# Cross-attention: order of the stages on ScalarE and TensorE within a step

## The edit

On ScalarE the part-0 exponential of the next item moves behind both copies of turned probabilities and behind the copy of `oT`; the part-1 exponential moves from the end of a step to the head of the following one (its offset becomes 0, so it handles the same item). On TensorE `values` and `output` change places. No instruction is added or removed.

```diff
-            stages = [(-1, copy_mixT), (0, lambda item: copy_probsT(0, item)), (2, copy_xnT),
-                      (1, lambda item: exponentials(0, item)), (0, lambda item: copy_probsT(1, item)),
-                      (1, lambda item: exponentials(1, item)), (-1, copy_oT), (2, copy_qT)]
+            stages = [(-1, copy_mixT), (0, lambda item: exponentials(1, item)), (0, lambda item: copy_probsT(0, item)),
+                      (2, copy_xnT), (0, lambda item: copy_probsT(1, item)), (-1, copy_oT),
+                      (1, lambda item: exponentials(0, item)), (2, copy_qT)]
...
-                     (0, lambda item: turn_probs(1, item)), (-1, turn_o), (2, queries), (-1, output), (0, values))
+                     (0, lambda item: turn_probs(1, item)), (-1, turn_o), (2, queries), (0, values), (-1, output))
```

## The computation

```python
qs, ks, vs = split(q @ Wq + bq), split(v @ Wk + bk), split(v @ Wv + bv)
scores = jnp.einsum('hbqd,hbkd->hbqk', qs, ks) * SCALE
att = jax.nn.softmax(scores, axis=-1)
out = jnp.einsum('hbqk,hbkd->hbqd', att, vs)
...
out = out @ Wo.T + bo          # second cross-attention only
```

## Baseline

| what | value |
|---|---|
| median of the runs | 3557.73 us |
| the profiled execution, its own time | 3552.97 us |
| its span | 3551.0 us |
| PE busy | 3115.0 us (88%) |
| DVE busy | 2180.5 us (61%) |
| ACT busy | 1647.3 us (46%) |
| granted PE clock over 45 to 186 us (first cross-attention) | 0.87 |
| granted PE clock over 418 to 590 us (second cross-attention) | 0.85 |

### Its profile

The page is one execution under the profiler, slowest core; times in us unless marked ns, Lnnn a source line. Parts: engine busy times, 40 slices in busy tenths (PEclk is TensorE's granted clock), DMA queues, the critical chain, the costliest instruction groups (busy, mean ns, idle before and its releaser), DMA issues. The chain is left out here.

```text
span 3551.0 us, 79891 instructions
## 1 busy us (share of the span) xinstructions
PE 3115.0 (88%) x30460; PEld 2673.0 (75%) x30460; DVE 2180.5 (61%) x3536; ACT 1647.3 (46%) x2580; POOL 1305.1 (37%) x1626
## 2 busy tenths in 40 slices
PE   5835685999898999899998989998899989899987
PEld 4623564888797888788887978888888879788886
DVE  4479543677645777546776457774477764577753
ACT  2434442555534555435555345554355554455542
POOL 0000223444424444334444244443344442444432
PEclk8878887999999999999999999999999999999998
DMA  3000001000111000110001110002110011100022
GB/s 121 0 36 0 5 10 39 21 22 18 35 53 50 23 20 16 57 61 21 21 22 33 58 48 20 20 16 61 57 23 20 20 32 58 48 20 20 17 62 76
DMA packets 87484, 120.61 MB, mean 34 GB/s; under 512 B 12974, under 2 KB 71354, under 8 KB 83642
## 3 DMA queue, kind: packets, MB, share of 16 engines
q1 hardware_dynamic: 73434, 66.54, 6.3%
q10 hardware_dynamic: 13792, 49.99, 5.4%
HBM read 61.30 MB, written 4.19 MB: 18 GB/s over the span
## 5 line engine op out<-in xcount | busy, mean ns | idle before, releaser
L1124 POOL TENSOR_TENSOR rot<-rot,sin_part 128x1024 f32<-128x1024 f32 x192 | 457.1, 2381 | 535.3 <-DVE rot L1222 535.3
L1131 POOL TENSOR_TENSOR rot<-rot,inverse 128x1024 f32<-128x1024 f32 x192 | 365.6, 1904 | 21.3
L1459 ACT ACTIVATE probs<-probs 128x1024 f32<-128x1024 f32 x192 | 203.4, 1059 | 350.7 <-DVE probs L1246 350.7
L1605 PE MATMUL pair<-wqkv_hi,x_hi 128*128 128x512 f32 x768 | 323.6, 421 | 37.2 <-issue 29.2
L1791 PE MATMUL pair<-x_hi,w_hi 128*114 128x256 f32 (+1 forms) x1152 | 330.4, 287 | 0.0
L1580 ACT ACTIVATE work<-pair,fw 114x256 f32<-114x256 f32 (+1 forms) x288 | 136.6, 474 | 411.3 <-PE pair L1793 373.0
L1793 PE MATMUL pair<-x_hi,w_lo 128*114 128x256 f32 (+1 forms) x1152 | 323.3, 281 | 0.0
L1792 PE MATMUL pair<-x_lo,w_hi 128*114 128x256 f32 (+1 forms) x1152 | 322.9, 280 | 0.0
L1607 PE MATMUL pair<-wqkv_hi,x_lo 128*128 128x512 f32 x768 | 305.6, 398 | 0.0
L1606 PE MATMUL pair<-wqkv_lo,x_hi 128*128 128x512 f32 x768 | 303.8, 396 | 0.0
L1410 ACT ACTIVATE work<-pair 128x1024 f32<-128x1024 f32 x192 | 195.2, 1017 | 225.7 <-PE pair L1607 225.7
(11 more groups left out here) (240 smaller groups left out, 8497.1 us busy)
## 6 DMA issues: line engine op xcount, KB each, us to landing
V<-V ACTq DMA_DIRECT2D x96, 260.0 KB, 2.9
probs<-in_attn_w SPq DMA_DIRECT2D x48, 384.0 KB, 3.2
fw<-in_ffn_w ACTq DMA_DIRECT2D x6, 2140.0 KB, 8.3
xs<-stream SPq DMA_DIRECT2D x194, 64.0 KB
xs<-stream SPq DMA_DIRECT2D x194, 63.5 KB
layer_tables<-in_rope SPq DMA_DIRECT2D x7, 1024.0 KB, 6.4
attn_rest<-in_attn_w ACTq DMA_DIRECT2D x6, 1152.0 KB, 5.4
xs<-stream SPq DMA_DIRECT2D x194, 0.5 KB
```

The source lines that it names most:

```text
L1124: pool.tensor_tensor(rot[i][:], rot[i][:], sin_part[i][:], ALU.add).then_inc(rotated[i][seq], 1)
L1131: pool.tensor_tensor(rot[i][:], rot[i][:], inv.to_broadcast([P, HEADS, HD]), ALU.mult)\
L1605: mm(out, hi[:, c, :], w_hi[:, c, :], start=(c == 0), stop=False)
```

## Measured

The kernel now needs 2.5% less time.

| | before | after |
|---|---|---|
| median of the runs | 3554.46 us | 3470.2 us (3465.77 to 3472.41, four runs) |
| span of the profiled execution | 3551.0 us | 3463.7 us |
| PE busy | 3115.0 us (88%) | 3081.5 us (89%) |
| first to last values, first cross-attention | 144.5 us | 103.1 us |
| first to last values, second cross-attention | 172.7 us | 122.5 us |

The ratio of after to before is 0.9747, with a 95% interval of 0.9721 to 0.9773. The kernel became about 2.5% faster, nearly twice the 1.3% that was forecast.

A forecast was written before the change was run, and what follows sets the result against it. The prediction took ScalarE's order to bound each cross-attention step: 15 x 1.4 + 15 x 1.8 = 48 us saved, so 3557.7 - 48 = about 3510 us, range 3485 to 3532.

The forecast's parts named there:

- Where the idle time came from: Both cross-attentions: ScalarE's exponential, waiting for DVE, delays copies PE needs; PE idles 1.82 and 2.04 us a step.
- The term that failed: the clock: PE's clock: a denser PE holding full clock longer saves more, staying at the lower clock a little less; no size given.
- A second term: Cross-attention steps: 0.4 us new waiting for the mixed values' turn in the first; 1.8 of 2.04 us gained in the second.
- The feared other side: Next item's first turn: late exponential brings back 1.8 to 2 us idle, about 3573 us; slower by over 0.5%: 0.03.

## Review

### Why the prediction was wrong

**What caused the gain.** The kernel fell from 3554.46 to 3470.2 us because ScalarE no longer makes PE (TensorE) wait for most of 2 us in every step of the two cross-attention loops, and because PE without that wait also kept its full clock. From the first to the last `values` (the matmuls of the probabilities with V) the two loops became 91.6 us shorter (144.5 to 103.1 us and 172.7 to 122.5 us). With PE's idle time filled by transposes that nobody uses, and every engine's order left as it was, the loops took 128.4 and 155.3 us: in these executions 33.5 us of the 91.6 came from the clock alone. The remaining 58.1 us (25.3 in the first loop, 32.8 in the second) is nearly all the waiting itself: PE's waits ahead of the values and the output product fell by 55.2 us. That split is less sure than the whole: by the times of all its runs the kernel with the filled idle time was 0.35% to 0.96% faster, an estimated 12 to 34 us.

**Where the idle time came from: right.** The forecast was that ScalarE sat on the next item's exponential, which waits for DVE (VectorE), while the second half of the turned probabilities lay ready, and that PE's 1.82 us ahead of the values and 2.04 us ahead of the output product would go. In the trace after, that copy starts 0.03 us behind its turn, and the two waits are 0.26 us and none. With ScalarE's new order alone the kernel took 3471.74 us; with PE's swap of `values` and `output` alone it took 3543.77 us, beside 3560.84 us of the kernel before.

**The term that failed: the clock.** The sum took 15 x 1.4 + 15 x 1.8 = 48 us of waiting off steps of 9.6 and 11.5 us, and left the granted clock as it was; a clock that stays up appeared only as a remark without a price. But those steps were a mixture of both levels. In the first loop the granted clock was 0.83 over 60 to 120 us, and at the full clock a step took 8.6 us, not 9.6. When the waiting went, the clock went to 0.99 over the first loop and 1.00 over the second, worth 33.5 us by the run with the filled idle time. The price was there to be read before: the mean step less a step at the full clock (in the first loop 119.95 to 128.59 us between the values of two items, 8.64 us) is 1.0 us, and in the second 11.5 less 10.5 (465.59 to 476.06 us) is again 1.0 us; 30 steps give about 30 us.

The Trainium skill has a rule of this kind: in "TensorE: Matmul & The Clock Gate", section "Loop structure matters more than you think", the loop nest decides whether the matmuls stay warm, and the bad case shown there has a long wait for a DMA between the matmuls. The trace agrees, with 0.83 granted before and 1.00 after over 60 to 120 us of the first loop. The wait here was for ScalarE, though, and it was short: 1.82 us a step.

**A second term, too small by 10 us.** The forecast gave back 0.4 us a step in the first loop, for a new wait ahead of the turn of the mixed values, and 0.24 us in the second. At the full clock the steps shrank by 25.3 / 15 = 1.69 us and 32.8 / 15 = 2.19 us instead of 1.4 and 1.8. The next item's first turn (1.10 us) runs right behind the values in the first loop, and together with the output product in the second it hides the exponential and the query copy, so hardly anything came back. That makes 58 us where 48 were forecast. In the second loop the step shrank by a little more than its 2.04 us of waiting, because the output product, the values and the first turn also follow each other more closely: from the start of these three to the turn of the mixed values it was 3.01 us before (464.52 to 467.53 us) and 2.85 us after (448.68 to 451.53 us).

**The feared other side did not come.** It was that the exponential, now late on ScalarE, would hold back the next item's first turn by the same 1.8 to 2 us. In the trace after, that turn starts at 111.65 us, as the values end: the exponential had ended at 111.47 us, and all that PE's weight loads waited for it is 0.20 us.

**What stays open.** Why the clock held at 1.00 at the beginning of the second loop before (402.8 to 575.5 us), with 2.04 us of waiting in the steps there too, and fell only after 470 us, no run here tells; nor why one step of the first loop (from 119.95 us) ran at the full clock behind the same wait as the step ahead of it. What the clock costs also differs between executions of the same kernel: beside the experiments the kernel before ran from 3540.95 us, with a granted clock of 0.957 over the whole execution, to 3579.73 us with 0.939. The swap's own share on top of ScalarE's new order (about 8 us in two traces) is below what the times resolve; without that order the swap shortened the second loop by 20.7 us in its trace, so the shares of the two edits do not simply add up.

### What to carry to other kernels

When PE waits a little in every step of a loop, read the granted clock of that loop before pricing the wait: a mean step longer than a step at full clock holds a second gain that the removed wait may release along with its own length. On an engine with a fixed order, put the work whose input is ready ahead of work that still waits for another engine, above all where the ready work releases PE. And to tell the two gains apart, fill the idle time with useless matmuls. If the filled step is as long as a step at the full clock was before (8.64 us for both in the first loop here), what the kernel gains by that is the clock's share.

### What was not expected of the hardware

Adding work made the kernel faster: 256 useless transposes of the identity (8 in each of 16 steps of both loops) took it from 3560.84 to 3526.63 us. Idle time of 1.15 to 1.24 us a step then remained ahead of the values and the output product, with the clock at 0.99 over each loop, while 1.82 us a step in the first loop before went with 0.83 over 60 to 120 us.
